# A first group on its own, an unrolled assignment and an earlier token copy in a four-block transformer kernel

## The chip, the cores and the metric

The kernel runs on one core of one Trainium2 chip. The metric is device time in microseconds for one execution. Its engines are TensorE (PE), VectorE (DVE), ScalarE (ACT), GpSimd (POOL) and SyncE (SP, which only issues DMAs here). Each engine runs its own stream of instructions in order, and the streams meet at semaphores.

## The reference

The tokens are 4 x 1024 rows of 128 values in float32. Four blocks follow one another, each as x = x + block(layernorm(x)). Cut to what matters:

```python
# 1 retention network: 2 layers, 16 heads of 8
p = layer_norm(x) @ proj_w + proj_b; q, k, v, xo = split(p)
scores = einsum(q, k) * decay; ret = (scores @ v) * silu(xo) @ reto_w; x = x + ret
x = x + gelu(layer_norm(x) @ ffn1_w) @ ffn2_w
# 2 balanced experts: 8 experts, 512 tokens each
taken = zeros(T)
for e in range(8):
    s = where(taken, -inf, scores[:, e]); idx = top_k(s, 512); taken[idx] = True
out = routed + gelu(layer_norm(routed) @ w1[e]) @ w2[e]
# 3 attention with relative positions and a Laplacian weight, causal
# 4 top-2 of 8 experts
score = relu(x @ rw1 + rb1) @ rw2 + rb2; gate = softmax over the two largest
out = sum over e of gate[:, e] * (relu(x @ W1[e] + b1[e]) @ W2[e] + b2[e])
```

## The kernel before

The 4096 tokens are 32 tiles of 128, handled as 8 groups of 4 tiles (`NG = 8`). Each group of the retention block is one unit of 512 columns; with two layers there are 16 units (`NK`).

**The head.** Layer normalisations of the retention block are collected in batches. `batches[q]` is a list of (kind, group): "first" is the outer normalisation of a group, "in" the one ahead of a layer. For each batch DVE takes statistics (`stats_of`, L1305), then aggregates them to mean and variance (`moments`, L1315). POOL turns variances into scale and shift in four dependent operations (`root`, L1824 to L1830, the second of them a power), and ACT applies them (`normalise`, L1050). A batch's columns stand side by side, so that POOL's four operations are as wide as the batch: four columns for each group. Batch 0 is the outer normalisation of groups 0 and 1. Batch 1 is "in" of groups 0 and 1 and "first" of group 2. After it PE transposes group 0 (L657), ACT copies it (`copy_in`, L1058) and PE projects it (L698); SP replicates v (L566), and the steady loop over periods of eight value columns begins.

**The assignment.** After the retention block, DVE finds for experts 0 to 6 the 512 largest keys among the free tokens (`assign(e)`). A key is split into a high and a low half; each half is found in four rounds of 16 thresholds. A round is a count over 512 columns (L1504), a matmul of 16 columns on PE that sums over partitions (L818), and a few short operations on the sums (L1520, L1522, L1524). `step` makes the next instruction wait for the last one's end on the semaphore `step_ok`; `summed` waits for PE on `count_ps`. The keys are 14 DMAs of 256 KB, two for each expert, which SP issues one behind the other (L612). DVE waits for all of them, and then runs a hardware loop (`Fori`) over the experts. In the loop the waited values depend on e, so they are held in a register, and register instructions stand between the others. PE has a loop of its own.

**The router of the last block.** For each group g, DVE normalises, PE transposes (L803), ACT copies the tokens from PSUM (`copy_top`, L1217), PE computes the hidden layer in four matmuls of 512 columns (L939), ACT applies relu (L1214), PE forms partial scores (L947), ACT copies them (`copy_parts`, L1221), PE adds them up (`router_logits`, L955) and DVE picks two experts (`choose`, L1675 on). PE's order in one turn is: hidden of g+1, logits of g-1, transposes of g+2, parts of g. ACT's order is: relu of g, copy of the parts of g-1, copy of the tokens of g+1.

The order on every engine is the order in which the code is written.

Of the kernel before, what the change touches and what calls it, by code (L numbers as in the profile page):

```python
# [21 lines left out]
ACT = mybir.ActivationFunctionType  # L22
# [7 lines left out]
NG = NT // 4  # L30
# [5 lines left out]
NE = 8  # L36
# [88 lines left out]
def after(n):  # L125

    return n + 1 + CREDIT


def mega_kernel(nc, w, out):  # L130
    with ExitStack() as ctx:
# [328 lines left out]
        def inputs_in(engine, *phases):  # L460
            for phase in phases:
                engine.wait_ge(loaded[phase], n_loads[phase])
# [34 lines left out]
        def norms_of(p):  # L497
# [3 lines left out]
            return [(kind, k) for kind, k, off in offsets if 0 <= k < (NK if kind in ("in", "ffn") else NG)]  # L501
        batches = [[("first", 0), ("first", 1)], [("in", 0), ("in", 1), ("first", 2)]]
        batches += [norms_of(p) for p in range(PERIODS)]
# [139 lines left out]
        def _(pe):  # L643
# [169 lines left out]

            with pe.Fori(0, NE - 1) as e:
                for n in range(COUNTS):
                    pe.wait_ge(count_in, COUNTS * e + (n + 1))
                    if n < COUNTS - 1:
                        m = nc.tensor.matmul(ps_fm[:, 0:16], count16[:, 0:1].to_broadcast([P, P]), digits16[:],  # L818
                                             start=True, stop=True)
                    else:  # L820
                        m = nc.tensor.matmul(ps_fm[:, 16:17], earlier16[:], count16[:, 2:3], start=True, stop=True)
                    m.then_inc(count_ps, 1)
# [206 lines left out]
        def _(act):  # L1029
            for s in names["act"]:  # L1030
                act.sem_inc(s, CREDIT)
            inputs_in(act, "retention")
            act.wait_ge(const_ok, 6)
# [62 lines left out]

            nc.scalar.preload_act_table(ACT.Silu)
            for x in batches[0] + batches[1][:1]:
                normalise(*x)
            copy_in(0)  # L1100
            for x in batches[1][1:]:
                normalise(*x)
            for i in range(4):
                copy_projection(0, i)
            for p in range(PERIODS):
                batch = batches[p + 1] if p else []
                for dv in range(HD):
# [18 lines left out]
                    if dv == 6 and NG <= p - 8 < NK:  # L1126
                        copy_score(p - 8)
                    for x in batches[p + 2]:
                        if x[0] == "in" and dv == 7:
                            normalise(*x)  # L1130
# [92 lines left out]
            for g in range(NG):  # L1223
                act.wait_ge(parts_ps, after(g - 2))
                relu_hidden(g % 2, rb1, lambda f: 4 * g + f)
                if g:
                    copy_parts(g - 1)
                if g + 1 < NG:
                    copy_top(g + 1)
            copy_parts(NG - 1)  # L1230
# [40 lines left out]
        def _(dve):  # L1271
# [124 lines left out]

            nc.vector.tensor_copy(gamma_ps, gamma_col).then_inc(gamma_ok, 1)
            inputs_in(dve, "x1")
            whole_batch(1)
            for T in range(1):  # L1400
                key_value(T)
            dve.wait_ge(gamma_ok, 1)
            for p in range(PERIODS):
                batch = batches[p + 2]
                for dv in range(HD):
# [16 lines left out]
                    if dv == 5 and batch:  # L1422
                        moments(p + 2)
                    if dv == 6 and NG <= p - 7 < NK:
# [123 lines left out]
            for e in range(NE - 1):  # L1548
                dve.wait_ge(key_in[e], 16 * 2)
            with dve.Fori(0, NE - 1) as e:  # L1550
                assign(e)
# [256 lines left out]
        def _(pool):  # L1808
# [49 lines left out]
            def shift_final(k):  # L1858
                pool.wait_ge(fin_g, after(k - NG))
                add_row(k, lnf_b[:, :]).then_inc(fin_b, 1)  # L1860

            inputs_in(pool, "retention")
            root(1)
            for T in range(1):
                if on_pool(T):
                    key_value(T)
            for p in range(PERIODS):
                for dv in range(HD):
# [7 lines left out]
                    if dv == 4 and NG <= p - 5 < NK:  # L1876
                        shift_final(p - 5)
                    if dv == 6 and batches[p + 2]:
                        root(p + 2)

# [91 lines left out]
```

## Time and profile before

| | before |
|---|---|
| timed runs, us | 1192.19, 1192.77, 1193.67 (median 1192.77) |
| the profiled execution's own time, us | 1191.26 |
| span of its trace, us | 1189.2 |
| busy: PE / DVE / ACT / POOL | 62% / 67% / 45% / 53% |
| chain that ended last: issue / PE / POOL / DVE / ACT / DMA | 30% / 28% / 18% / 13% / 7% / 4% |
| mean granted TensorE clock | 0.827 of full |

The span is what the trace covers; the profiled execution's time is 2.06 us longer. The chain is followed back from the last instruction; its "issue" is time in which an engine waited for nothing that the profile shows. Busy shares are means over stages that have different limits. No engine is near 100%, so the waits of each stage say more than the shares. The stages, in microseconds from the span's start: head to about 34, retention to 410, keys and assignment to 601, balanced experts to 690, attention to 860, router to 931, ranks and dispatch to 964, the 72 blocks of the top-2 experts and their results to the end.

### The profile page before, as it was taken

To read this page: it belongs to the slowest core of one execution; us is meant where nothing else is said; L and a number is where in the kernel's file an instruction comes from. 1 tells how busy PE (TensorE), PEld (TensorE's weight loads), DVE (VectorE), ACT (ScalarE), POOL (GpSimd) and SP (SyncE) were. 2 spreads that over 40 slices of the span, in tenths; PEclk is the share of its full clock that TensorE was granted. 3 is DMA by queue.
4 is the path that set the end of the run, shared out by engine and by line. 5 is a ranking of instruction groups with operands and counts; after the bars stand their busy time and mean duration, and the time that the engine had idled before them with its cause. 6 is when DMAs were issued, how large, how long until landed. Compare 5 with 4: busy or idle time off the path is not lost.

```text
span 1189.2 us, 15845 instructions
## 1 busy us (share of the span) xinstructions
PE 738.1 (62%) x3989; PEld 488.0 (41%) x3989; DVE 795.5 (67%) x2282; ACT 536.9 (45%) x1169; POOL 625.9 (53%) x646
## 2 busy tenths in 40 slices
PE   2559999999777400000159846776678467888780
PEld 1124544545445300000127634554434157777770
DVE  2799989889843338888820077999945975444445
ACT  3347676677455500000014316777645334444444
POOL 1799999999943400000057632444421237777770
PEclk9779999999988555555559969999889569999996
DMA  3876565564310150000051120000010001111117
GB/s 101 212 160 141 128 154 113 133 148 97 94 44 18 36 132 0 0 0 0 0 179 54 48 75 1 1 0 1 1 45 28 1 18 49 49 49 49 49 50 220
DMA packets 68283, 79.54 MB, mean 67 GB/s; under 512 B 7520, under 2 KB 42720, under 8 KB 68224
## 3 DMA queue, kind: packets, MB, share of 16 engines
q1 hardware_dynamic: 61568, 65.21, 22.3%
q0 software_dynamic: 6656, 13.64, 3.7%
q8 instruction: 24, 0.39, 0.1%
q14 instruction: 35, 0.29, 0.1%
HBM read 31.71 MB, written 13.57 MB: 38 GB/s over the span
## 4 chain that ended last, share of the span: by engine, by line
issue 30%; PE 28%; POOL 18%; DVE 13%; ACT 7%; DMA 4%; SPq 0%; DVEq 0%; POOLq 0%; ACTq 0%
POOL top_d L1951 5%; POOL x_rows L1941 5%; DVE hid L1640 4%; PE ps L754 4%; PE ps L710 3%; PE ps L939 3%; PE ps L853 3%; PE ps L720 2%; PE ps L870 2%; PE ps L698 2%; DVE hid L1739 2%; POOL decays L1847 2%; POOL arena L1838 2%; DMA x_rows<-y_d,decays 1%; POOL norm_rs L1826 1%
## 5 line engine op out<-in xcount | busy, mean ns | idle before, releaser
L818 PE MATMUL ps<-digits,count 128*128 128x16 f16 x56 | 10.9, 194 | 141.0 <-DVE xT L1504 141.0
L1884 POOL TENSOR_TENSOR xT<-dispatch,decays 128x512 f16<-128x512 f32 x2 | 2.0, 1046 | 183.0 <-DVE decays L1565 183.0
L1941 POOL DMA_INDIRECT x_rows<-y_d,decays x72 | 77.6, 1078 | 30.8 <-issue 21.6
L1918 POOL TENSOR_TENSOR hid<-hid 128x512 f32<-128x512 f32 (+3 forms) x48 | 47.9, 997 | 78.1 <-DVE hid L1640 52.3
L1640 DVE RECIPROCAL hid<-hid 128x512 f32<-128x512 f32 (+3 forms) x32 | 83.1, 2619 | 7.8 <-ACT hid L1193 7.5
L1838 POOL TENSOR_TENSOR arena<-moe_w,k_slots 128x512 f32<-128x512 f32 x64 | 81.4, 1272 | 12.5 <-DMA moe_w<-v_sb 12.5
L1951 POOL DMA_INDIRECT top_d<-x_rows,decays x72 | 71.4, 992 | 28.7 <-issue 18.9
L1357 DVE TENSOR_TENSOR_SCAN decay_rows<-ps,decay_rows,arena 128x512 f32<-128x512 f32 x64 | 81.0, 1268 | 4.4 <-POOL arena L1838 4.4
L1245 ACT ACTIVATE hid<-ps,k_slots 128x128 f32<-128x128 f32 x288 | 81.7, 373 | 2.7 <-PE ps L998 2.7
L1847 POOL TENSOR_TENSOR arena<-decay_rows,q_quads 128x512 f32<-128x512 f32 x64 | 81.0, 1272 | 2.9 <-DVE decay_rows L1357 2.6
L1136 ACT ACTIVATE xT<-xT 128x512 f16<-128x512 f16 x2 | 1.2, 620 | 178.9 <-POOL xT L1884 178.9
L1847 POOL TENSOR_TENSOR decays<-decay_rows,q_quads 128x512 f32<-128x512 f32 x64 | 81.0, 1276 | 0.6 <-DVE decay_rows L1357 0.6
L1357 DVE TENSOR_TENSOR_SCAN decay_rows<-ps,arena 128x512 f32<-128x512 f32 x64 | 77.1, 1208 | 5.0 <-POOL arena L1838 4.9
L1050 ACT ACTIVATE xn<-R,norm_nb,norm_rs 128x128 f32<-128x128 f32 x160 | 64.6, 482 | 33.8 <-POOL norm_nb L1830 33.3
L1007 PE MATMUL ps<-moe_w,hid 128*128 128x128 f32 x576 | 79.3, 281 | 0.3 <-ACT hid L1245 0.3
L998 PE MATMUL ps<-q_quads,moe_w 128*128 128x128 f32 x576 | 78.2, 280 | 1.6 <-ACT q_quads L1238 1.6
L998 PEld LDWEIGHTS ps<-q_quads,moe_w 128*128 128x128 f32 x576 | 71.7, 196 | 2.4 <-ACT hid L1245 1.7
L919 PE MATMUL ps<-R,hid 128*128 128x128 f32 x288 | 46.8, 304 | 40.9 <-POOL hid L1918 21.0
L1007 PEld LDWEIGHTS ps<-moe_w,hid 128*128 128x128 f32 x576 | 70.4, 192 | 1.1 <-ACT hid L1245 0.5
L710 PE MATMUL ps<-xT,ffn_w 128*128 128x512 f32 x128 | 67.8, 644 | 3.8 <-ACT x_rows L1088 3.8
L1238 ACT ACTIVATE q_quads<-ps 128x128 f32<-128x128 f32 x72 | 20.0, 277 | 107.4 <-PE ps L990 107.4
L818 PEld LDWEIGHTS ps<-digits,count 128*128 128x128 f16 x56 | 5.8, 104 | 146.3 <-DVE xT L1504 146.3
(283 smaller groups left out, 2107.2 us busy)
## 6 DMA issues: line engine op xcount, KB each, us to landing
moe_w<-v_sb SPq DMA_DIRECT2D x128, 256.0 KB, 4.9
X<-in_L_attn_x_dram SPq DMA_DIRECT2D x4, 512.0 KB, 6.0
moe_w<-in_L_ffn_w_dram SPq DMA_DIRECT2D x8, 256.0 KB, 4.8
moe_w<-in_L_ffn_w_dram SPq DMA_DIRECT2D x1, 2048.0 KB, 9.1
tokens_d<-xn SPq DMA_DIRECT2D x8, 256.0 KB, 2.3
decay_rows<-in_L_ffn_W_dram SPq DMA_DIRECT2D x1, 2048.0 KB, 10.3
R<-moe_d SPq DMA_DIRECT2D x4, 512.0 KB, 6.2
y_d<-xn SPq DMA_DIRECT2D x8, 256.0 KB, 2.3
```

What stands on the lines that cost most here:

```text
L710: nc.tensor.matmul(ps_ring[(f + 1) % 2][:, :], ffn1_w[:, l, P * f:P * (f + 1)], xT[:, 1, :], start=True, stop=True).then_inc(h_ps, 1)
L998: m = nc.tensor.matmul(ps_bh[u][:, P * f:P * (f + 1)], w1_now[:, k, P * f:P * (f + 1)], block_xT[:, u, :], start=True, stop=True)
L1007: m = nc.tensor.matmul(ps_by[u], rows512[:, u, P * f:P * (f + 1)], w2_now[:, k, P * f:P * (f + 1)], start=f == 0, stop=f == FF - 1)
L1050: a = nc.scalar.activation(dst[:, j, :], rows_of(src, k)[:, j, :], ACT.Identity, bias=norm_nb[:, u, c + j:c + j + 1], scale=norm_rs[:, u, ...
L1245: a = nc.scalar.activation(rows512[:, u, P * f:P * (f + 1)], ps_bh[u][:, P * f:P * (f + 1)], ACT.Relu, bias=b1_now[:, k, f:f + 1])
L1357: nc.vector.tensor_tensor_scan(state[:, dv, :], gamma_ps.to_broadcast([P, 512]), kv_ring[:, T % 4, :], state[:, dv, 511:512] if k % 2 else ...
L1640: nc.vector.reciprocal(recip_sb[:, i % 2, 0:n], z_sb[i % 3][:, 0:n]).then_inc(recip_ok, 1)
L1838: nc.gpsimd.tensor_tensor(kv_ring[:, T % 4, :], v_rep[:, T % HD, :], k_sb[:, k % 2, :], ALU.mult).then_inc(kv_pool, 1)
L1847: nc.gpsimd.tensor_tensor(qs_ring[T % 8], state[:, dv, :], q_sb[:, k % 2, :], ALU.mult).then_inc(qs_ok, 1)
L1918: nc.gpsimd.tensor_tensor(w_sb[:, i % 2, 0:n], gelu_sb[:, i % 2, 0:n], recip_sb[:, i % 2, 0:n], ALU.mult).then_inc(w_ok, 1)
L1941: nc.gpsimd.indirect_dma_start(out=block_x[:, b % 4, :], out_offset=None, in_=y_d, in_offset=bass.IndirectOffsetOnAxis(ap=token_of[:, b:b ...
L1951: nc.gpsimd.indirect_dma_start(out=top_d, out_offset=bass.IndirectOffsetOnAxis(ap=choice_of[:, b:b + 1], axis=0), in_=block_y[:, b % 4, :] ...
```

## The change

There are three edits. In the head, batch 1 is split: "in" of group 0 alone is a batch, and "in" of group 1 with "first" of group 2 is the next; all later batches move up by one number. The waits of ACT and POOL for the constants of the retention stage ("retention", whose last load is `repeated`) and DVE's wait for the second part of x stand behind what doesn't need them, and ACT's table is loaded ahead of all waits. In the assignment, the loops of PE and DVE over the experts are written out seven times, and DVE waits for each expert's keys ahead of its own pass. In the router, ACT copies the tokens of group g+1 ahead of the parts of group g-1.

```diff
-        batches = [[("first", 0), ("first", 1)], [("in", 0), ("in", 1), ("first", 2)]]
+        batches = [[("first", 0), ("first", 1)], [("in", 0)], [("in", 1), ("first", 2)]]
...
-            with pe.Fori(0, NE - 1) as e:
+            for e in range(NE - 1):
                 for n in range(COUNTS):
...
-            inputs_in(act, "retention")
+            nc.scalar.preload_act_table(ACT.Silu)
             act.wait_ge(const_ok, 6)
...
-            nc.scalar.preload_act_table(ACT.Silu)
-            for x in batches[0] + batches[1][:1]:
+            for x in batches[0] + batches[1]:
                 normalise(*x)
+            inputs_in(act, "retention")
             copy_in(0)
-            for x in batches[1][1:]:
+            for x in batches[2]:
                 normalise(*x)
...
+                if g + 1 < NG:
+                    copy_top(g + 1)
                 if g:
                     copy_parts(g - 1)
-                if g + 1 < NG:
-                    copy_top(g + 1)
...
+            whole_batch(1)
             inputs_in(dve, "x1")
-            whole_batch(1)
+            whole_batch(2)
...
             for e in range(NE - 1):
                 dve.wait_ge(key_in[e], 16 * 2)
-            with dve.Fori(0, NE - 1) as e:
                 assign(e)
...
+            root(1)
             inputs_in(pool, "retention")
-            root(1)
+            root(2)
```

In the diff's other lines the numbers of batches are one higher.

On DVE in the head, the piece of the difference from the last constant to the first product (`norm_st` are the statistics, `norm_mv` mean and variance):

```order
 L1397 COPY ps<-small 128x1 [waits loaded_retention]
+L1305 BN_STATS norm_st<-R 128x6 [waits normed,norm_moments]
+L1305 BN_STATS norm_st<-R 128x6 x3
+L1315 BN_AGGR norm_mv<-norm_st 128x2 [waits norm_root,norm_stats]
+L1315 BN_AGGR norm_mv<-norm_st 128x2 x3
 L1305 BN_STATS norm_st<-R 128x6 [waits normed,norm_moments,loaded_x1]
 L1305 BN_STATS norm_st<-R 128x6 x3
-L1305 BN_STATS norm_st<-R 128x6 [waits normed]
-L1305 BN_STATS norm_st<-R 128x6 x3
 L1305 BN_STATS norm_st<-X 128x6 x4
 L1315 BN_AGGR norm_mv<-norm_st 128x2 [waits norm_root,norm_stats]
```

Group 0's statistics are aggregated on their own, ahead of those of group 1 and of the wait for the second part of x.

On DVE in the assignment, one round of `search_key` in the loop before:

```order
L1513 SCALAR_TENSOR_TENSOR cols<-cols 128x1
L1485 REGISTER_ALU
L1515 TENSOR_TENSOR cols<-cols,search 128x1 [waits step_ok]
L1485 REGISTER_ALU
L1496 REGISTER_ALU [waits step_ok]
L1520 TENSOR_SCALAR holds,cols<-ps 128x16 [waits count_ps]
L1485 REGISTER_ALU
L1522 SCALAR_TENSOR_TENSOR cols<-cols 128x1 [waits step_ok]
```

The same round in the changed kernel (its lines are one higher):

```order
L1514 SCALAR_TENSOR_TENSOR cols<-cols 128x1
L1516 TENSOR_TENSOR cols<-cols,search 128x1 [waits step_ok]
L1521 TENSOR_SCALAR holds,cols<-ps 128x16 [waits count_ps,step_ok]
L1523 SCALAR_TENSOR_TENSOR cols<-cols 128x1 [waits step_ok]
L1525 SCALAR_TENSOR_TENSOR failing<-holds,ps 128x16
```

The register instructions are gone, and the wait for `step_ok` that one of them carried is now on the reading instruction itself.

On ACT in the router, from the relu of group 1 on (L1214 relu, L1217 tokens, L1221 parts):

```order
 L1214 ACTIVATE hid<-ps,vectors 128x512 [waits top_h_ps,parts_ps]
 L1214 ACTIVATE hid<-ps,vectors 128x512 [waits top_h_ps] x3
+L1217 ACTIVATE R<-ps 128x512 [waits t4_ps]
 L1221 ACTIVATE xT<-ps 128x512 [waits logit_ps,parts_ps]
+L1214 ACTIVATE hid<-ps,vectors 128x512 [waits top_h_ps,parts_ps]
+L1214 ACTIVATE hid<-ps,vectors 128x512 [waits top_h_ps] x3
 L1217 ACTIVATE R<-ps 128x512 [waits t4_ps]
```

The copy of the tokens, which waits for PE's transposes, stands ahead of the copy of the parts, which waits for the matmuls behind those transposes. The pattern is the same for six groups.

## Rows read from the trace of the kernel before

**Rows 1.** Timeline of ACT, head: start us, us, what, [idle before <-releaser].

```profile
12.90 1.28 ACT L1097 ACT_TABLE_LOAD   x1 [12.90 <-DMA repeated<-in_repeated_dram]
14.19 3.18 ACT L1050 ACTIVATE R<-X,norm_nb,norm_rs 128x128 f32<-128x128 f32 x8
23.30 1.65 ACT L1050 ACTIVATE xn<-R,norm_nb,norm_rs 128x128 f32<-128x128 f32 x4 [5.92 <-POOL norm_nb L1830]
...
26.95 1.64 ACT L1050 ACTIVATE xn<-R,norm_nb,norm_rs 128x128 f32<-128x128 f32 x4
...
30.02 0.67 ACT L1088 ACTIVATE v_sb<-ps,vectors 128x512 f32<-128x512 f32 x1
```

**Rows 2.** Timeline of DVE, head.

```profile
15.97 0.87 DVE L1305 BATCH_NORM_STATS2 norm_st<-R 128x6 f32<-128x128 f32 x4 [2.25 <-ACT R L1050]
17.41 0.87 DVE L1305 BATCH_NORM_STATS2 norm_st<-R 128x6 f32<-128x128 f32 x4 [0.57 <-ACT R L1050]
...
19.09 0.91 DVE L1315 BATCH_NORM_AGGREGATE norm_mv<-norm_st 128x2 f32<-128x6 f32 x12
```

**Rows 3.** Timeline of POOL, head, and the only root of four columns.

```profile
11.98 0.20 POOL L1830 TENSOR_TENSOR norm_nb<-zeros,norm_ms 128x8 f32<-128x8 f32 x1
...
20.41 2.27 POOL L1826 TENSOR_TENSOR norm_rs<-norm_ve,mhalf 128x12 f32<-128x12 f32 x1
...
406.87 1.01 POOL L1826 TENSOR_TENSOR norm_rs<-norm_ve,mhalf 128x4 f32<-128x4 f32 x1
```

**Rows 4.** Timeline of SP, and the DMA view of that stretch: size, us to landing.

```profile
423.43 0.60 SPq L612 DMA_DIRECT2D arena<-keys_d  x1
...
arena<-keys_d SPq DMA_DIRECT2D x1, 256.0 KB, 3.9
```

**Rows 5.** Timeline of DVE, the loop's first pass.

```profile
439.60 0.69 DVE L1528 TENSOR_TENSOR hid<-decay_rows,hid 128x512 f32<-128x512 f32 x1 [18.47 <-DMA arena<-keys_d]
...
443.10 0.16 DVE L1515 TENSOR_TENSOR cols<-cols,search 128x1 f32<-128x1 f32 x1
443.40 0.17 DVE L1520 TENSOR_SCALAR_CACHE_REDUCE holds<-ps 128x16 f32<-128x16 f32 x1
...
457.13 1.22 DVE L1541 TENSOR_TENSOR_SCAN hid<-hid,xn 128x512 f32<-128x512 f32 x1
458.38 0.15 DVE L1543 TENSOR_TENSOR cols<-cols,ps 128x1 f32<-128x1 f32 x1
```

**Rows 6.** Timeline of PE, the same pass.

```profile
443.06 0.19 PE L818 MATMUL ps<-digits,count 128*128 128x16 f16 x1 [1.72 <-DVE xT L1504]
```

**Rows 7.** Waits of DVE, 400 to 610: us in total, times, longest.

```profile
DVE hid L1528 <- DVE hid L1545: 3.3, 6, 0.6
...
DVE holds L1520 <- issue: 0.2, 1, 0.2
```

**Rows 8.** Line view of L1528: operation, count, duration min/median/max in ns, first and last start.

```profile
L1528 DVE TENSOR_TENSOR hid<-decay_rows,hid x7: 692/693/693, 439.6 to 564.3; 128x512 f32<-128x512 f32 x7
```

**Rows 9.** Waits of PE, 866 to 932.

```profile
PE ps L939 <- ACT R L1217: 8.8, 8, 1.2
```

**Rows 10.** Timeline of PE, one turn of the router.

```profile
886.14 1.07 PE L947 MATMUL ps<-hid,rw 128*32 128x512 f32 x8
888.41 3.70 PE L939 MATMUL ps<-R,rw 128*128 128x512 f32 x8 [1.21 <-ACT R L1217]
```

**Rows 11.** Timeline of ACT, the same turn.

```profile
884.97 0.69 ACT L1214 ACTIVATE hid<-ps,vectors 128x512 f32<-128x512 f32 x1 [0.17 <-PE ps L939]
887.28 0.60 ACT L1221 ACTIVATE xT<-ps 128x512 f32<-128x512 f32 x1 [1.62 <-PE ps L947]
887.77 0.59 ACT L1217 ACTIVATE R<-ps 128x512 f32<-128x512 f32 x1
```

**Rows 12.** Timeline of DVE, start of the next turn's choice.

```profile
892.94 0.19 DVE L1675 TENSOR_TENSOR score<-psb,repeated 128x32 f32<-128x32 f32 x1 [1.77 <-PE psb L955]
```

**Rows 13.** Windows, retention: us, busy of PE, PEld, DVE, ACT, POOL, PEclk, DMA, GB/s.

```profile
120.00:160.00 40.00, 36.98 (x185) 20.14 (x184) 36.14 (x72) 29.70 (x53) 39.37 (x39) 1.00 0.63 141
```

More of the change, by code:

```diff
@@ L1105, in _ @@
             for p in range(PERIODS):
-                batch = batches[p + 1] if p else []
+                batch = batches[p + 2] if p else []
                 for dv in range(HD):
@@ L1127, in _ @@
                         copy_score(p - 8)
-                    for x in batches[p + 2]:
+                    for x in batches[p + 3]:
                         if x[0] == "in" and dv == 7:
@@ L1403, in _ @@
             for p in range(PERIODS):
-                batch = batches[p + 2]
+                batch = batches[p + 3]
                 for dv in range(HD):
@@ L1422, in _ @@
                     if dv == 5 and batch:
-                        moments(p + 2)
+                        moments(p + 3)
                     if dv == 6 and NG <= p - 7 < NK:
@@ L1877, in _ @@
                         shift_final(p - 5)
-                    if dv == 6 and batches[p + 2]:
-                        root(p + 2)
+                    if dv == 6 and batches[p + 3]:
+                        root(p + 3)
             pool.wait_ge(ids_ok, 1)
```

## The prediction

> **What bounds the kernel now.** I read the chain that ended last first, then the timeline of each place that the change touches, then the waits there. The chain spreads over every engine, none with a third of it (the table of the profile above has the shares): there is no single bound, and each stage has its own. Each of the three places lies between stages that have to follow one another, so what is won there moves all later work by the same amount, unless something that doesn't move takes over.
>
> The head is a chain from ACT to DVE to POOL to ACT. ACT sits idle until the constants land, loads its table for 1.28 us and starts to normalise at 14.19 [rows 1]. The scale and shift that it then needs had been ready since 11.98 + 0.20 = 12.18 [rows 3]. Later it waits 5.92 us for the root of batch 1, whose statistics cover three groups [rows 1, 2].
>
> In the assignment DVE stands for 18.47 us until the last of the 14 key loads lands [rows 5]. Expert 0's second load was issued at 423.43 and took 3.9 us [rows 4]: its keys were there at 427.3. The loop then loses 3.3 us in six gaps from one pass to the next [rows 7], and little gaps inside a pass.
>
> In the router PE waits in each turn 1.21 us for ACT's copy of the tokens [rows 10]. ACT was through with relu at 884.97 + 0.69 = 885.66, but waited for PE's parts until 887.28 and copied the tokens at 887.77 [rows 11]. Those tokens were transposed ahead of the parts, so by 886.2.
>
> **The head.** ACT's table load and its wait for the constants go from the path, so it starts when POOL's shift is ready. From POOL's end to ACT's start I take 0.04 us, so 12.22 instead of 14.19: 1.97 earlier. DVE's statistics of group 0 hang on ACT's fourth normalisation and start at 15.97 - 1.97 = 14.00. Four statistics are 0.87 and four aggregates 0.91 x 4/12 = 0.30 [rows 2], so they end at 15.2. Before, ACT started 23.30 - 20.00 = 3.30 us behind the aggregates' end. The root is now four columns wide and not twelve, and its power takes 1.01 and not 2.27 [rows 3], so 3.30 - 1.26 = 2.04. ACT normalises group 0 at about 17.2 instead of 23.3: 6.1 us earlier. The constants landed at 12.9, so ACT's wait for them ahead of the copy costs nothing.
>
> What is late next is root 2. Its statistics of group 1 need ACT's eighth normalisation, 12.22 + 3.18 = 15.4; two groups take 1.68 (17.41 to 19.09) and eight aggregates 0.61, so they end at 17.9. Interpolated between the two widths the power takes 1.64, which makes 3.30 - 0.63 = 2.67 and readiness at 20.6. ACT asks for it 26.95 - 23.30 = 3.65 behind 17.2, at 20.8. The cover is 0.2 us thin; with the wide power's full 2.27 it would be missed by 0.4. Behind that ACT runs without idling to the copy of v at 30.02 and SP's replication follows it, so the start of the retention stage moves by as much. I take 6.0; bounds are 1.97 (only the table moved) and 6.1. Beside the retention stage the extra four short POOL operations of the new batch cost nothing, since POOL waits there. The later loads of x stand behind the replication in SP's queue and move with it.
>
> **The keys.** DVE starts its first pass at 427.35, if a landed load releases it as promptly as elsewhere, instead of 439.60: 12.25 us. The other experts' keys were all there at 439.6, before pass 1 can start at 427.35 + 19.3. The loads' own traffic runs beside pass 0; should it slow that pass by a tenth, this costs 2 us, the lower bound is 10.
>
> **Straight code.** The six gaps of 3.3 us shrink to the usual 0.04 us between dependent operations, and the gap behind the last pass does too: 3.1 + 0.2 = 3.3. In a pass, L1520 comes eight times. It starts 0.14 us behind the end of L1515 (443.26 to 443.40), where a register instruction carries the wait for `step_ok`. L1543 waits for both semaphores itself, and starts 0.03 us behind the scan's end (458.35 to 458.38) [rows 5]. PE's matmul ended at 443.25 [rows 6], so PE doesn't hold L1520 more than 0.01 us earlier. Eight of these and one more of the same sort at L1530, each 0.11 too long, are 0.97 a pass, 6.8 in seven passes. The bounds are 0 (the 0.14 is PE's answer travelling) and 6.8. I take 6.8, as L1543 is the nearest row. A pass took (564.3 - 439.6)/6 = 20.8 us [rows 8]; less 0.97 and the gap of 0.5 it takes 19.3.
>
> The Trainium skill gives a compare-and-branch 108 ns (Advanced Engine Details and Errata, Control Flow Timing). The row shows 0.55 us for one turn of the loop, branch, registers and waits together. By the page's figure six turns would give back 0.65 us instead of 3.1, and the sum would be 2.4 us smaller; the row is the loop itself, so I go by it.
>
> What straight code may cost is its loading. DVE shows one idle stretch put down to issue in this stage, 0.2 us in the first pass [rows 7]. If all seven passes idle like the first, 6 x 0.2 = 1.2 us are lost, and if PE's code does the same to them, 2.4. I take 0, as the stage's straight code behind the loop shows no such idling, and keep 2.4 for the range. The assignment's sum: 12.25 + 3.3 + 6.8 = 22.3 us.
>
> **The router.** ACT can copy the tokens at 886.2 and be done at 886.8, while PE is in its parts until 886.14 + 1.07 = 887.21 [rows 10]. So PE goes on at 887.2, not 888.41. The copy of the parts starts at 887.28 as before and now has the time of the hidden layer, 3.5 us, before PE's sums of the parts want it. Six copies change places and six waits of 1.21 are 7.3 of the 8.8 us in [rows 9]. A turn, 7.18 us from copy to copy, shrinks to 5.97 and is then PE alone, back to back. The next in line is DVE: it idles 1.77 us in each turn [rows 12], more than the 1.21 that are taken, so it keeps up. I take 7.3; from below 5 if the copies collide with a relu in some turns.
>
> **Sum.** 6.0 + 22.3 + 7.3 = 35.6 us. The profiled execution took 1191.26, so it gives 1155.7. The median of the timed runs stands 1.5 us above that execution, and I keep this: 1157.2, so 1157.
>
> **Rivals.**
>
> *The two-semaphore wait costs the same without a register.* L1543 speaks against it; for it, that this row is one kind of instruction only. The small gaps stay, 6.8 us are not won: 1164. The Trainium skill says that for an instruction that waits for several engines extra semaphore instructions may be put ahead (Perfetto Trace Analysis, Identifying Dependency Chains). By that rule this rival holds; [rows 5] have one place of each sort and differ.
>
> *The head's gain stops at the retention stage.* Early in it DVE and POOL wait for replicated v, whose loads compete with those of x. If that traffic stays where it was, the 6.0 us are lost: 1163. Against it: both are issued behind v in one queue.
>
> *Code loading.* All passes pay as the first, and PE's unrolled loop likewise: 1.2 to 2.4 us, 1158 to 1160.
>
> *A router turn bound by ACT or DVE*, so that half of its gain goes: 1161.
>
> *Slower: the clock in the retention stage.* From 120 to 160 PE is busy 36.98 of 40 us at granted clock 1.00 (2.4 GHz) [rows 13]. If the moved head leaves PE at 1.2 GHz there, its work doubles, and each 40 us cost up to 37. About 40 us of the stage at that clock eat the whole gain; 80 would give about 1194. For it: the head's matmuls are few and spaced. Against: the order and the spacing of work behind the head stay, and PE came to full clock in this stage before.
>
> **How the numbers follow.** The forecast as worked 0.60, with its own range 1154 to 1160; the two-semaphore wait 0.11; the head's gain lost 0.08; code loading 0.09; the router 0.06; two of these together (1168 to 1171) 0.03; the clock, slower than before, 0.02; something else that cancels the gain 0.01. Below the forecast I go to 1153, since the gaps of other register instructions in the loop may shrink too. Above, 1165 takes in each single rival. About 0.2% (2.4 us) is what a measurement can tell from no change. All cases but the last two are over 20 us faster: faster 0.97, same 0.01, slower 0.02.
>
> **What would show it.** ACT's table load before 5 us, normalisation of group 0 near 17.2 and SP's first replication near 24.7 (it follows the copy of v). DVE's wait for keys near 6 us, and the operation that reads the keys 19.3 us apart. The gap ahead of the one that reads the counts 0.03 to 0.04. Router copies of the parts 6.0 us apart and PE's wait for tokens at 1.6 us in total. The prediction is wrong if passes take over 20 us, if PE in the router waits in each turn again, or if the stages between these places change their length by more than 3 us.

## The result: 1159.12 us, and the profile after

The changed kernel took 1159.12 us in the median of four runs (1158.57 to 1160.24), against 1193.07 (1192.19 to 1193.67) for the kernel before in four runs on the same chip. The ratio is 0.9715, with a 95% interval of 0.9699 to 0.9730: 34.0 us faster. The forecast of 1157.0 with its range 1153 to 1165 holds. Measured once more beside a later experiment it took 1157.17 us (six runs, 1156.38 to 1159.93), ratio 0.9699 (0.9686 to 0.9713). Two of the eleven runs of the kernel before in that later comparison (1273.41 and 2605.12 us) were in a slower state and are left out of its ratio. The sum behind the forecast was 35.6 us. That it came so near is partly luck: as the stages below show, straight code gave 4 us less than its two terms, and the keys, the head and the router gave 1.7 us more.

The profiled execution took 1158.57 us at a span of 1156.5 (mean granted clock 0.834 of full). Busy: PE 64%, DVE 69%, ACT 46%, POOL 54%. The chain that ended last is as mixed as before:

```profile
PE 30%; issue 29%; POOL 17%; DVE 12%; ACT 7%; DMA 4%; SPq 0%; DVEq 0%; POOLq 0%; ACTq 0%
```

**The head.** Timeline of ACT after, to compare with [rows 1]: start us, us, what, [idle before <-releaser].

```profile
11.08 3.19 ACT L1050 ACTIVATE R<-X,norm_nb,norm_rs 128x128 f32<-128x128 f32 x8 [8.13 <-POOL norm_nb L1830]
16.19 1.65 ACT L1050 ACTIVATE xn<-R,norm_nb,norm_rs 128x128 f32<-128x128 f32 x4 [1.93 <-POOL norm_nb L1830]
...
19.90 1.64 ACT L1050 ACTIVATE xn<-R,norm_nb,norm_rs 128x128 f32<-128x128 f32 x4
```

ACT now waits for POOL's shift in both operations; group 0 is normalised at 16.19 instead of 23.30, and its wait fell from 5.92 to 1.93 us. Group 1 follows without a wait. The constants are not wholly off the path: DVE's small copy L1397, which waits for their last load `repeated`, still stands ahead of group 0's statistics. In DVE's timeline it idled 0.42 us for that load in this profile, and 0.93 us in the profile of "sooner keys" (an experiment below), where group 0 was normalised 5.62 us behind ACT's first operation and not 5.1:

```profile
12.87 0.16 DVE L1397 COPY ps<-small 128x1 f32<-128x1 f32 x1 [0.42 <-DMA repeated<-in_repeated_dram]
```

```profile
13.26 0.16 DVE L1397 COPY ps<-small 128x1 f32<-128x1 f32 x1 [0.93 <-DMA repeated<-in_repeated_dram]
```

**The keys.** Timeline of DVE after, the beginning of the first pass, to compare with [rows 5].

```profile
417.95 0.69 DVE L1529 TENSOR_TENSOR hid<-decay_rows,hid 128x512 f32<-128x512 f32 x1 [6.32 <-DMA arena<-keys_d]
...
420.07 0.17 DVE L1521 TENSOR_SCALAR_CACHE_REDUCE holds<-ps 128x16 f32<-128x16 f32 x1
...
421.34 0.16 DVE L1516 TENSOR_TENSOR cols<-cols,search 128x1 f32<-128x1 f32 x1
421.62 0.17 DVE L1521 TENSOR_SCALAR_CACHE_REDUCE holds<-ps 128x16 f32<-128x16 f32 x1
```

The wait for keys is 6.32 us and no longer 18.47. But L1521, which was L1520, still starts 0.12 us behind the end of L1516 (421.50 to 421.62). PE's matmul of that round, in the timeline of PE:

```profile
421.30 0.20 PE L818 MATMUL ps<-digits,count 128*128 128x16 f16 x1 [1.54 <-DVE xT L1505]
```

In the line view (operation, count, duration in ns, first and last start) L1529 now stands from 418.0 to 537.2, so a pass takes (537.2 - 418.0)/6 = 19.87 us; 19.3 were expected.

```profile
L1529 DVE TENSOR_TENSOR hid<-decay_rows,hid x7: 691/693/693, 418.0 to 537.2; 128x512 f32<-128x512 f32 x7
```

**The router.** Timeline of PE after, one turn, to compare with [rows 10], and the waits of PE in the router stage (us in total, times, longest), to compare with [rows 9].

```profile
856.96 1.07 PE L947 MATMUL ps<-hid,rw 128*32 128x512 f32 x8
857.95 3.70 PE L939 MATMUL ps<-R,rw 128*128 128x512 f32 x8
```

```profile
PE ps L939 <- ACT R L1217: 1.6, 2, 0.8
```

The hidden layer follows the parts without the 1.21 us; of the 8.8 us of waits 1.6 are left, at the two groups ahead of the steady turns.

### The profile page after: what moved, and what is told of

Same layout as the page of the kernel before. It is cut to its first block, busy times and chain, and to the rows that moved or that the text cites. A ratio compares the mean times of both kernels' runs of the same rounds, so it can differ in the third digit from the quotient of the medians.

```text
span 1156.5 us, 15461 instructions
## 1 busy us (share of the span) xinstructions
PE 735.1 (64%) x3989; PEld 486.6 (42%) x3989; DVE 797.1 (69%) x2282; ACT 537.6 (46%) x1169; POOL 628.5 (54%) x650
## 4 chain that ended last, share of the span: by engine, by line
PE 30%; issue 29%; POOL 17%; DVE 12%; ACT 7%; DMA 4%; SPq 0%; DVEq 0%; POOLq 0%; ACTq 0%
POOL top_d L1952 5%; POOL x_rows L1942 5%; PE ps L754 4%; DVE hid L1640 4%; PE ps L710 4%; PE ps L939 3%; PE ps L853 3%; PE ps L720 2%; PE ps L870 2%; PE ps L698 2%; DMA x_rows<-y_d,decays 2%; DVE hid L1739 2%; PE ps L728 2%; POOL arena L1838 1%; POOL decays L1847 1%
## 5 line engine op out<-in xcount | busy, mean ns | idle before, releaser
L818 PE MATMUL ps<-digits,count 128*128 128x16 f16 x56 | 10.9, 194 | 123.0 <-DVE xT L1505 123.0
L1952 POOL DMA_INDIRECT top_d<-x_rows,decays x72 | 71.5, 993 | 29.5 <-issue 18.3
L919 PEld LDWEIGHTS ps<-R,hid 128*128 128x128 f32 x288 | 40.2, 208 | 58.3 <-POOL hid L1919 39.3
```

What stands on the lines that cost most here:

```text
L919: x = nc.tensor.matmul(ps_av[group % 2][:, P * j:P * (j + 1)], w_sb[:, i % 2, c:c + P], v_all[:, TPS * b + m, :], start=m == 0 and j == 0, ...
L1952: nc.gpsimd.indirect_dma_start(out=top_d, out_offset=bass.IndirectOffsetOnAxis(ap=choice_of[:, b:b + 1], axis=0), in_=block_y[:, b % 4, :] ...
```

## Where the time went, stage by stage

Each number is a stretch between two instructions in a profiled execution, from their line views: to the first replication of v (L566), from there to the last copy of scores (L1393), from there to the first read of keys (L1528 or L1529), one pass, from the last addition of attention (L1634) to the last choice (L1685), all in us. The line numbers are those of the kernel before; in the others they are a few higher or lower. "Again" is the second profile of the changed kernel; the experiments are told below.

| kernel | head | retention | to the keys | pass | router |
|---|---|---|---|---|---|
| before | 30.7 | 383.6 | 25.3 | 20.78 | 70.0 |
| after | 23.7 | 381.1 | 13.2 | 19.87 | 63.5 |
| after, again | 24.1 | 382.2 | 13.0 | 19.85 | 61.6 |
| head only | 24.2 | 384.2 | 24.6 | 20.82 | 69.5 |
| assignment only | 30.4 | 383.5 | 13.1 | 19.82 | 69.7 |
| router only | 30.6 | 381.9 | 26.4 | 20.78 | 61.6 |
| straight code, all keys awaited | 30.1 | 382.8 | 25.8 | 19.82 | 69.6 |
| one operation more in the head | 25.9 | 382.7 | 13.1 | 19.87 | 61.7 |
| two operations more | 27.3 | 382.3 | 13.2 | 19.88 | 61.6 |
| one step doubled | 23.7 | 382.5 | 13.0 | 20.45 | 63.5 |
| PE's loop kept | 24.5 | 381.9 | 13.1 | 19.88 | 61.6 |
| sooner keys | 24.1 | 383.6 | 10.1 | 19.82 | 61.6 |
| table only | 27.6 | 382.3 | 26.5 | 20.78 | 69.7 |
| moments only | 26.3 | 384.2 | 26.2 | 20.78 | 69.7 |

From the table, with the means of the kernels that have the old and the new form of a stage: the head gives 30.5 - 24.1 = 6.4 us, the keys 25.8 - 13.1 = 12.7, seven passes with the end of the last 6 x 0.91 + 0.6 = 6.1 (the stretch behind the last read of keys fell from 36.9 to 36.3), the router 69.7 - 61.6 = 8.1. The sum is 33.3, and 34.0 were measured. The pair of profiles of the timed comparison alone would give other shares (head 7.0, retention 2.5, keys 12.1, router 6.5): one execution differs from the next by this much.

## The experiments

**Each part alone.** The first three kernels are the kernel before with one of its three edits; the fourth has the written-out passes without the separate waits for keys.

```diff
             for e in range(NE - 1):
                 dve.wait_ge(key_in[e], 16 * 2)
-            with dve.Fori(0, NE - 1) as e:
+            for e in range(NE - 1):
                 assign(e)
```

> The head edit alone (batches, constants' waits, table), the rest as before. Theory: it moves the start of the retention stage (SP's first replication of v, at 30.7 before) to about 24.7, and the stage keeps its work; what changes in its length is where stretches of half clock fall on PE's matmuls. So the replication is 6 to 7 us earlier, the read of the first keys (439.6 before) 4 to 10 us earlier, and the time 5 to 9 us lower, about 1186. Rival: the new batches themselves shorten the stage's end by 2.5 us; then the keys are read 9.5 us earlier and the time is 1183.5.

Measured: 1185.10 us (1184.17 to 1186.50), ratio 0.9955 (0.9939 to 0.9972), 6.3 us less than the 1191.39 of the kernel before in the same comparison. The first keys were read at 433.0 instead of 439.6, 6.6 us earlier: the theory, and not the rival's 9.5.

> The assignment's edits alone (both loops written out, own waits for keys). Theory: the first pass starts 12.2 us earlier and the loop's end is 18.3 us earlier than before, since a pass takes 19.87 and not 20.8 us: time about 1175. Rival (what I had forecast): 22.3 us, 1171.

Measured: 1171.68 us (1170.44 to 1174.27), ratio 0.9835 (0.9818 to 0.9852), 19.7 us less (17.6 to 21.7). Passes were 19.82 us long. The interval takes in the theory's 18.3 us and not the rival's 22.3; the rival's 1171 was hit only because the kernel before took 1191.39 here and not 1193.

> The router edit alone. Theory: six turns lose 1.2 to 1.27 us each, PE's wait for the token copies falls from 8.8 to 1.6 us: 7.3 us, 1186. In the changed kernel only 6.1 us of it were left at the stage's end, which the theory puts down to the clock's fall onto the last two groups; here the stage starts at another phase, so 6 to 8 us. Rival: the order itself gives only 6.1 us, as DVE's choices of the last groups bound the tail: 1187 in any phase.

Measured: 1184.77 us (1182.32 to 1186.63), ratio 0.9954 (0.9936 to 0.9972), 6.6 us less (3.3 to 7.6). The profiled execution was the fastest of the four, and its router stage took 61.6 us, 8.1 less than with the old order; so the rival's bound of 6.1 us in any phase does not hold, and the timed runs as a group gave less than that one profile.

> Both loops written out, but DVE waits for all experts' keys ahead of the first pass as before. It takes the wait apart from the code. Theory: the first pass starts at about 439.3 as before (0.3 us less without the loop's entry), passes are 19.87 us apart, so 6.2 to 6.5 us are won: 1186.8. Rival (forecast): 10.1 us, 1183. Second rival: own waits and straight code help each other, then less than 6 here.

Measured: 1184.84 us (1183.63 to 1186.37), ratio 0.9950 (0.9932 to 0.9967), 6.6 us less. DVE stood for the keys as long as before:

```profile
438.69 0.69 DVE L1528 TENSOR_TENSOR hid<-decay_rows,hid 128x512 f32<-128x512 f32 x1 [19.01 <-DMA arena<-keys_d]
```

The parts add up: 6.3 + 19.7 + 6.6 = 32.6 us of 34.0. Each of them is known to about 2 us, and beyond that no dependence of one on another shows. Straight code is worth 6.6 us and not the predicted 10.1; the separate waits for keys are the other 19.7 - 6.6 = 13.1.

**Why straight code gave less: one step doubled.** In the six rounds of a pass in which PE's counts have to be waited for, the step ahead of the counts is done twice:

```diff
                                 step(nc.vector.tensor_tensor(col(5), digits, thr_const[:, it + 1:it + 2], ALU.add))
+                                step(nc.vector.tensor_tensor(col(5), digits, thr_const[:, it + 1:it + 2], ALU.add))
```

and likewise in the half's other form.

> The changed kernel with the one DVE step (L1516 or L1518) that stands between a round's clamp and the counts doubled, in the six rounds of each pass in which PE had to be waited for, 42 steps in all. The step writes the same result twice. A step takes about 0.19 us from start to start. Theory (in these rounds L1521 waits for PE's counts, which arrive about 0.09 us later than DVE itself would let it start): each costs 0.19 - 0.09 = 0.10 us, 4.3 us in all, passes of 20.5 us, and the gap ahead of L1521 falls from 0.12 to 0.03. Rival (the 0.12 is DVE's own, the price of the wait for two semaphores): each costs the full 0.19, 8.0 us in all, passes of 21.0 us, and the gap stays at 0.12.

Measured: a pass of 20.45 us, so (20.45 - 19.87)/6 = 0.10 us for each doubled step. In the timeline of DVE the gap is 0.03 us (422.81 + 0.16 = 422.97, to 423.00):

```profile
422.61 0.16 DVE L1516 TENSOR_TENSOR cols<-cols,search 128x1 f32<-128x1 f32 x1
422.81 0.16 DVE L1517 TENSOR_TENSOR cols<-cols,search 128x1 f32<-128x1 f32 x1
423.00 0.17 DVE L1523 TENSOR_SCALAR_CACHE_REDUCE holds<-ps 128x16 f32<-128x16 f32 x1
```

Half of the added step vanished. That is what the theory said and the rival didn't: the wait for two semaphores itself costs 0.03 us, and the 0.12 are PE's answer, which reaches DVE about 0.12 us behind the modelled end of the matmul. The kernel as a whole took 1166.02 us (1163.99 to 1167.84), 6.9 more than the changed one. This total lies between the theory's 4.3 and the rival's 8.0 and would not decide between them; the passes and the gap do. The 42 steps explain 4.1 us (6 x 0.58 and 0.6 behind the last read of keys). The rest lies in stages whose code is the same, against the first profile of the changed kernel: 1.4 us in retention, and 0.4 to 0.7 us each in the balanced experts, in attention and in the last stage. The router is not part of it; it took 63.5 us in both.

**PE's loop kept.** DVE's passes are written out, PE's are a loop as before.

```diff
-            for e in range(NE - 1):
+            with pe.Fori(0, NE - 1) as e:
                 for n in range(COUNTS):
```

> The changed kernel with PE's part of the seven searches as a loop again, DVE's still straight. Theory (PE waits for DVE in each round and at the end of each pass, so its branch lies beside DVE's work; the passes are DVE's and the way of the counts): same within 0.2%, passes of 19.9 us. Rival (PE's register waits are on the path as well): each round's counts come about 0.1 us later, 56 x 0.1 = 5.6 us, passes of 20.6 us.

Measured: 1156.47 us (1155.91 to 1159.10), passes of 19.88 us. Against the changed kernel, which took 1159.12 and 1157.17, that is no loss. The whole gain of straight code is DVE's; PE waits for DVE in all 56 matmuls, 123.0 us in the waits of either kernel.

```profile
PE ps L818 <- DVE xT L1505: 123.0, 56, 11.2
```

**Does the retention stage give back part of the head?** In the pair of profiles the first replication moved by 7.0 us and the last score copy by 9.5. One or two operations of ACT were put on the path of the head, to shift everything behind it:

```diff
             copy_in(0)
+            nc.scalar.activation(pad[:], zeros[:, 0:1].to_broadcast([P, 1920]), ACT.Identity, bias=zeros[:, 0:1], scale=1.0)
             for x in batches[2]:
```

The kernel with two has the same operation once more, behind a wait for the first one's end.

> The changed kernel with one more ACT operation of 1920 columns (some 1.7 to 1.9 us) in the head, behind the copy of group 0 and so on the path to SP's first replication. Everything behind it starts later and nothing else is different. Theory (the places of PE's half-clock stretches fall elsewhere when the stage starts at another time): replication at about 25.5 and not 23.7, but the stretch from there to the last score copy is not 381.1 us again; it comes out anywhere between 379 and 384 (the spread of before and the four kernels with one part), and likewise the router stage between 61.6 and 63.5; so the whole moves by something other than the 1.8 us, between 0 and +5. Rival (the retention stage is as long as its work): every later stage keeps its length within 0.3 us, the time is the changed kernel's plus 1.8 us, 1161.

> The same with two such operations one behind the other (3.4 to 3.8 us). Theory: the stage from replication to the last score copy has another length again, not proportional to the delay: with no delay, one and two it is not a line. Rival: lengths kept, time about 1159.1 + 3.6 = 1162.7.

> The changed kernel itself once more, beside the one with sooner keys and on the same chip. Expected: 1159 within 1.5 us; its profile shows how far the retention stage (381.1 us from the first replication to the last score copy) and the router stage (63.5 us) vary from one execution of one kernel to the next. Theory (the clock's half-speed stretches fall as the timing of the program lets them, and the same program nearly repeats): within 0.5 us of these. Rival (they fall by chance in each execution): they differ by 1 to 3 us, as they do from kernel to kernel.

Measured: with one operation 1158.61 us (1157.64 to 1159.96), with two 1162.16 (1160.03 to 1164.07), the changed kernel again 1157.17. The head grew by 1.8 and 3.2 us against the second profile, the retention stage took 382.7 and 382.3 us where the changed kernel itself had 381.1 and 382.2. My theory, that the stage's length follows the moment at which it starts, found no support, and the changed kernel differs from itself by 1.1 us there and by 1.9 us in the router, as the rival of the last expectation had it and not its theory. The rival's number for one operation, 1161, was missed too: the 1.8 us are smaller than what the medians of one kernel differ by (1159.12 and 1157.17). Its 1162.7 for two operations came close to the 1162.16. Over all fourteen profiles the stage takes 381.1 to 384.2 us, with the old head (381.9, 382.8, 383.5 and 383.6) as with the new one. So the extra 2.5 us of the first comparison lie within what executions differ by, and nothing is seen to take the head's 6.4 us back: the head alone gave 6.3 us.

The router has two lengths in kernels with the new order: 61.6 or 61.7 us in six profiles, 63.5 in two, and the changed kernel itself has shown both. Its last four groups of matmuls, in the timeline of PE, first of the profile with 63.5 and then of the second profile:

```profile
886.00 1.07 PE L947 MATMUL ps<-hid,rw 128*32 128x512 f32 x8
887.78 1.34 PE L955 MATMUL psb<-small,xT 128*128 128x8 f32 x8 [0.71 <-ACT xT L1221]
889.05 1.94 PE L947 MATMUL ps<-hid,rw 128*32 128x512 f32 x8
891.71 1.88 PE L955 MATMUL psb<-small,xT 128*128 128x8 f32 x8 [0.72 <-ACT xT L1221]
```

```profile
886.12 1.06 PE L947 MATMUL ps<-hid,rw 128*32 128x512 f32 x8
887.90 1.06 PE L955 MATMUL psb<-small,xT 128*128 128x8 f32 x8 [0.72 <-ACT xT L1221]
888.88 1.07 PE L947 MATMUL ps<-hid,rw 128*32 128x512 f32 x8
890.67 1.15 PE L955 MATMUL psb<-small,xT 128*128 128x8 f32 x8 [0.72 <-ACT xT L1221]
```

The windows of PE (us, busy, PEclk, DMA share, GB/s) of the same two profiles say why: from 888 on the granted clock was 0.55 (near 1.2 GHz throughout) in the first, and 0.95 in the second until 891.9, when the work was done.

```profile
884.00:888.00 4.00, 3.29 (x21) 1.00 0.00 0
888.00:892.00 4.00, 3.28 (x18) 0.55 0.02 4
```

```profile
884.00:888.00 4.00, 3.28 (x21) 1.00 0.00 0
888.00:891.90 3.90, 3.10 (x24) 0.95 0.02 4
```

PE's last steady turns were at 2.4 GHz in both. In one execution the clock fell to 1.2 GHz at the beginning of the thinly occupied end and in the other behind it. The kernel with the doubled step shows the same two last groups as the first fence, with 1.94 and 1.88 us. The clock also rose later in these two: their first group of L939 took 5.65 and 5.64 us, at a granted clock of 0.65, against 5.21 to 5.34 us at 0.69 to 0.70 in the six profiles with the shorter stage. Why rise and fall come where they do isn't settled.

**The head taken apart.** First ACT's table load and its wait for the constants alone, then the separate batch alone.

```diff
-            inputs_in(act, "retention")
+            nc.scalar.preload_act_table(ACT.Silu)
             act.wait_ge(const_ok, 6)
...
-            nc.scalar.preload_act_table(ACT.Silu)
-            for x in batches[0] + batches[1][:1]:
+            for x in batches[0]:
                 normalise(*x)
+            inputs_in(act, "retention")
+            normalise(*batches[1][0])
             copy_in(0)
```

> The kernel before with ACT's table load first and its wait for the constants behind the eight first normalisations; the batches of second moments are as before. Theory (the terms of the head as predicted): ACT normalises from about 12.2 instead of 14.2, everything behind moves by 1.97 us, group 0 is normalised at 21.3 and the first replication comes at 30.5 - 2.0 = 28.5; time -2.0 us against before. Rival (DVE's statistics or POOL's root wait for constants or a load that lands no sooner): group 0 stays at 23.3, the replication above 30.

Measured: 1189.45 us (1187.17 to 1193.92), ratio 0.9977 (0.9961 to 0.9993), 2.2 us less.

In the kernel with the separate batch alone, POOL's and DVE's waits stand as in the changed kernel, and ACT's table load and wait as in the kernel before.

> The kernel before with group 0's second moments as a batch of their own, ACT's table load and its wait for the constants where they were. Theory: group 0 is normalised at 17.2 + 2.0 = 19.2 and the first replication comes at 24.1 + 2.0 = 26.1, 4.4 us sooner than before; with the other part this makes the 6.4 us of the whole head. Rival (root 2 of group 1 is late without the early table, or the two parts need each other): the replication comes at 27 or later, and the parts make less than 6.4 us together.

Measured: 1188.69 us (1184.28 to 1193.33), ratio 0.9968 (0.9951 to 0.9984), 3.0 us less; its interval (1.9 to 5.8 us) takes in the expected 4.4. The profiles tell more, if the start of the chain is taken out: POOL had the first shift ready between 10.65 and 12.18 us in the fourteen profiles, although their code is the same up to it. ACT of "table only", then of "moments only":

```profile
11.00 3.18 ACT L1050 ACTIVATE R<-X,norm_nb,norm_rs 128x128 f32<-128x128 f32 x8 [8.05 <-POOL norm_nb L1831]
20.16 1.65 ACT L1050 ACTIVATE xn<-R,norm_nb,norm_rs 128x128 f32<-128x128 f32 x4 [5.98 <-issue]
```

```profile
13.84 3.18 ACT L1050 ACTIVATE R<-X,norm_nb,norm_rs 128x128 f32<-128x128 f32 x8
18.83 1.65 ACT L1050 ACTIVATE xn<-R,norm_nb,norm_rs 128x128 f32<-128x128 f32 x4 [1.81 <-POOL norm_nb L1831]
```

From the first normalisation to that of group 0 it is 9.16 us with the old batch (before: 23.30 - 14.19 = 9.11) and 4.99 with the new one. So the separate batch gives 4.1 us, and the table load with the wait the rest, what lay between POOL's shift and ACT's start. That was 2.01 us in the profile of before, as predicted (1.97), but 2.21 to 2.90 us in the other four that load the table behind the constants, and 0.10 us in "table only" (10.90 to 11.00). The prediction had 6.1 - 1.97 = 4.1 for the batch.

**A better version.** SP stores the keys when the last of them stand, without waiting for one more step of their preparation, and expert 0's two loads are waited for one by one.

```diff
-            sp.wait_ge(key_ok, 3)
+            sp.wait_ge(key_ok, 2)
...
-                    sp.dma_start(keys[:, e, :], src).then_inc(key_in[e], 16)
+                    sp.dma_start(keys[:, e, :], src).then_inc(key_in[NE - 1 if e == 0 and h else e], 16)
...
+                if e == 0:
+                    dve.wait_ge(key_in[NE - 1], 16)
...
-                dve.wait_ge(key_in[e], 16 * 2)
+                dve.wait_ge(key_in[e], 16 * (2 if e else 1))
```

> The changed kernel with two edits ahead of the searches: SP stores the keys as soon as the last of them stand (key_ok 2, not 3), which is about 2.1 us sooner (408.98 and not 411.06), and expert 0's two loads have a semaphore each, so that DVE starts its first operation of pass 0 on the one that landed and waits for the other ahead of the next. Theory (keys are on the path: DVE stood 6.3 us for them): the first operation of pass 0 moves from 418.0 to about 414.8, the sum is 2.1 + 1.1 = 3.2 us, a time of about 1156. Rival 1 (the store waits for SP or for the write's own time, and so lands no sooner): same as the changed kernel, 1159. Rival 2 (only the sooner store pays, the second load being as late as ever for the second operation): 1157.

Measured: 1154.64 us (1151.51 to 1155.56), ratio to before 0.9668 (0.9654 to 0.9682). The changed kernel, on the same chip, had 0.9699 (0.9686 to 0.9713), and the ranges of their runs (1151.51 to 1155.56 and 1156.38 to 1159.93) don't meet. It is 2.5 us faster than the changed kernel and 39.4 us faster than the kernel before. DVE's wait for the keys shows where:

```profile
417.76 0.69 DVE L1529 TENSOR_TENSOR hid<-decay_rows,hid 128x512 f32<-128x512 f32 x1 [3.20 <-DMA decay_rows<-keys_d]
```

It is 3.20 us instead of 6.32, and it is released by another load. The stretch to the keys fell from 13.1 to 10.1 us. Both edits pay, as the theory had it (2.1 + 1.1): from the last copy of scores to SP's store of the keys it was 404.82 to 411.06 = 6.24 us and is 407.75 to 411.90 = 4.15, 2.1 less; from the first load's issue to DVE's first read it was 413.34 to 417.95 = 4.61 and is 414.19 to 417.76 = 3.57, 1.0 less.

## Why the prediction was right, and where it wasn't

**Keys: 12.25 predicted, 12.7 measured** from the stages and 13.1 from the kernels; in the pair of profiles the wait itself fell by 18.47 - 6.32 = 12.15. Right, by the mechanism named. The first pass isn't slowed by the traffic of the later loads beside it: it took 19.77 us (417.95 to 437.72), the mean is 19.87.

**Loop gaps: 3.3 predicted.** The six gaps are gone. The Trainium skill's 108 ns for a compare-and-branch (Advanced Engine Details and Errata, Control Flow Timing) would, as an estimate, have given 0.65 for six; this case does not bear that price out for a whole turn. The row of 0.55 us for a turn was the right one. In the changed kernel the second pass starts 0.03 us behind the first (437.00 + 0.69 = 437.69, to 437.72).

```profile
437.00 0.69 DVE L1546 TENSOR_TENSOR hid<-hid 128x512 f32<-128x512 f32 x1
437.72 0.69 DVE L1529 TENSOR_TENSOR hid<-decay_rows,hid 128x512 f32<-128x512 f32 x1
```

**Register hops: 6.8 predicted, about 3 measured. This is the step that failed.** The prediction read that PE's matmul ended at 443.25 and concluded that PE doesn't hold the reading instruction. The end of a matmul is modelled in this profile, and the answer came about 0.12 us later. In each pass six of the nine places have PE's answer next in line, and only 0.02 us are won there (0.14 to 0.12); three places, where PE had long been done, win the predicted 0.11. In the first round the gap was 0.14 before (441.00 + 0.69 = 441.69, to 441.83) and is 0.03 after (419.35 + 0.69 = 420.04, to 420.07). DVE's timelines, before and after:

```profile
441.00 0.69 DVE L1529 TENSOR_TENSOR hid<-hid 128x512 f32<-128x512 f32 x1
441.83 0.17 DVE L1520 TENSOR_SCALAR_CACHE_REDUCE holds<-ps 128x16 f32<-128x16 f32 x1 [0.15 <-DVE hid L1529]
```

```profile
419.35 0.69 DVE L1530 TENSOR_TENSOR hid<-hid 128x512 f32<-128x512 f32 x1
```

Together that is 3 x 0.11 + 6 x 0.02 = 0.45 us a pass, 3.2 in seven. The lengths of the passes say the same: 0.91 us less, of which 0.52 are the gap between passes; the other 0.39 are the 0.45 less one odd stall of 0.35 us (told of under the rivals), spread over six passes. I had named the lower bound for exactly this reason ("the 0.14 is PE's answer travelling") and then took the upper one, since the row of L1543 was nearest. It was nearest in its wait, but not in who it waits for. The first rival (no gain at the hops) comes somewhat nearer to the small gaps than the forecast, but by the wrong cause: the doubled step shows that the wait for two semaphores is as cheap as [rows 5] had it.

The Trainium skill says that extra semaphore instructions may be put ahead where an instruction waits for several engines (Perfetto Trace Analysis, Identifying Dependency Chains). No run here puts a price on such an instruction with a constant target. The register instruction that carried a wait did cost 0.11 us in the first round, while two waits on one instruction cost 0.03, so here the merged form was the cheaper one.

**Head: 6.0 predicted, 6.4 measured.** The batch's 4.1 us came as worked out. The table's term is not a fixed 1.97: it is the time by which the constants and the load of the table come behind POOL's shift, 2.0 to 2.9 us in five profiles, and this is where the mean gains its 0.4 us. The thin cover held: group 1's shift was ready at 19.42, and ACT came at 19.90, 0.5 us later and not 0.2. In part this was a slip in the sum: 15.4 + 1.68 + 0.61 is 17.7 and not 17.9, so the cover worked out to 0.4.

**Router: 7.3 predicted, 8.1 measured** in six of eight profiles. A turn of PE takes 5.91 us and not 5.97 (852.16 to 881.69 in five turns, second profile), which makes 1.27 us a turn for six turns, 7.6 us. The rest goes with where the clock rises and falls, and no run ties it to the order: the first group of L939 took 5.14 to 6.01 us in the six profiles with the old order (6.01 in that of before) and 5.21 to 5.34 in these six, and the last group of L955 1.17 to 1.88 us and 1.06 to 1.16. In the profile of the timed comparison the slower end of the stage took 1.9 of the 8.1 back. DVE kept up: it idled 1.77 us a turn before [rows 12] and 0.47 now, so 1.3 us are used up. A further gain on PE of more than that 0.47 would make DVE the bound; this is argued, and no run tries it.

**The rivals.** The head's gain passes through the retention stage. The clock in the retention stage: no. From 113 to 153 us, the stretch that was 120 to 160, the granted clock is 1.00 and PE is busy 36.98 of 40 us, both as before. (That rival's figures don't fit together: at up to 37 us for each 40, the 1194 belongs to 40 us of the stage and not to 80.) A router turn bound by ACT or DVE: no, each turn gave 1.27 us. Code loading: one stall of 0.2 us put down to issue as before, none for each pass.

```profile
DVE holds L1521 <- DVE cols L1516: 0.5, 1, 0.5
...
DVE holds L1521 <- issue: 0.2, 1, 0.2
```

These are DVE's waits in the assignment after. The first, 0.5 us, happened once in seven passes. It stands at the same round of the third pass in both profiles of the changed kernel, in those with one and two operations more in the head and in that with PE's loop kept; with sooner keys it is in the sixth pass, and with the assignment's edits alone or one step doubled there is none. Two kernels that keep the loop ("head only" and "moments only") show one of 0.4 us in their first pass, both 13.8 us behind the first read of keys. So it goes with the program and not with the execution, and PE's straight code is not its cause. That it is DVE's code being loaded would fit, but isn't shown.

**My own test of failure** said that the prediction is wrong if stages between the places change their length by more than 3 us. None did, but retention came near (2.5), and only the repeated profile showed that this is spread. Passes were to take 19.3 us; they took 19.87, just inside the limit of 20.

## What to carry to other kernels

Where an engine reads the answer of a short matmul, count its arrival from a place where the answer is waited for, not from the matmul's modelled end; the upper bound of a hop's gain holds only where the other engine has long been done. A stage's length in one pair of profiles tells nothing below its spread: take several kernels that leave the stage as it is, and compare those first. Splitting a wait so that each consumer asks only for its own load was the largest gain (13 us), and gave 1.0 us more when the first consumer's two loads were split again.

## What the runs showed of the hardware

- Where VectorE waited for the result of a 16-column matmul, it read it about 0.12 us behind the matmul's modelled end (421.50 to 421.62), and an added 0.19 us step in front of the reader cost only 0.10.
- A wait for two semaphores on one VectorE instruction cost no more than 0.03 us behind the instruction before it.
- The same program's router stage took 61.6 or 63.5 us, as the granted clock fell to 1.2 GHz behind or ahead of PE's last two groups; its retention stage took 381.1 and 382.2 us.
- POOL's power took longer the wider it was: 1.01 us for 4 columns, 1.64 to 1.68 for 8 in the head, 2.27 for 12 in the head before (2.35 in the mean of its nine), 3.02 for 16.
- POOL's first shift was ready at 10.65 to 12.18 us in fourteen profiles of kernels that have the same code up to it. With the changed head the first replication followed it by 12.57 to 12.70 us in five of six profiles, and by 13.20 in the sixth, where DVE waited 0.93 us for the constants; with the old head, which waited for the constants, by 18.5 to 19.4.
